# Row maxima of causal attention: the four diagonal tiles of a chunk as one piece, masked by VectorE

## The edit

Before, each of the 16 query tiles of a unit has one piece whose last 128 columns are the diagonal tile; a second matmul (L1497) adds a mask of -1e30 above the diagonal to those columns, as identity times mask in bfloat16. After it, the four diagonal tiles of a chunk form the first piece of the chunk: four matmuls of 128 columns, each with queries and keys of its own, into one bank. VectorE adds the mask, broadcast over the four tiles, writing 512 columns to SBUF (`causal`), and takes four maxima from there with one reduction, which waits for the addition to end. The bank is given free by the addition. The pieces left of the diagonal in the chunk's own block have 128, 256 and 384 columns. `pm` has a fifth column per tile for the diagonal maxima. The number of pieces stays 40 per unit.

```diff
 def max_pieces(i):
-    return [(qt, s, min(CH, (qt + 1) * P - CH * s)) for qt in range(TC * i, TC * i + TC) for s in range(i + 1)]
+    near = [(TC * i, i, CH)] + [(TC * i + a, i, a * P) for a in range(1, TC)]
+    return near + [(qt, s, CH) for qt in range(TC * i, TC * i + TC) for s in range(i)]
...
-        pm = arena_c[:, 4416:4544].rearrange("p (s t k) -> p s t k", s=2, k=CB)
+        pm = arena_c[:, 4416:4576].rearrange("p (s t k) -> p s t k", s=2, k=CB + 1)
+        causal = arena_c[:, 6912:7424].rearrange("p (t c) -> p t c", t=TC)
...
-            for dst, src in ((mask_qk, masks), (identb, ident[:, :])):
-                nc.vector.tensor_copy(dst, src)
             nc.vector.memset(pm, -3.0e38).then_inc(qk_scaled, 1)
...
-                        nc.vector.tensor_reduce(pm[:, v % 2, qt, s:s + 1], bank[n % SB][:, 0:w], X, ALU.max).then_inc(s1_read, 1)
+                        if k == 0:
+                            nc.vector.tensor_tensor(causal, bank[n % SB].rearrange("p (t c) -> p t c", t=TC),
+                                                    masks.unsqueeze(1).to_broadcast([P, TC, P]), ALU.add).then_inc(s1_read, 1)
+                            dve.wait_ge(s1_read, n + 1)
+                            nc.vector.tensor_reduce(pm[:, v % 2, qt:qt + TC, CB:CB + 1].rearrange("p t k -> p (t k)"), causal, X, ALU.max)
+                        else:
+                            nc.vector.tensor_reduce(pm[:, v % 2, qt, s:s + 1], bank[n % SB][:, 0:w], X, ALU.max).then_inc(s1_read, 1)
...
-                last = nc.tensor.matmul(out[:, 0:w], QS[0:KS_ROWS, u % RING, qt * P:(qt + 1) * P],
-                                        KS[0:KS_ROWS, u % RING, CH * s:CH * s + w], start=True, stop=True)
-                if CH * s + w == (qt + 1) * P:
-                    last = nc.tensor.matmul(out[:, w - P:w], identb, mask_qk, start=False, stop=True, skip_group_check=True)
+                if k == 0:
+                    for t in range(TC):
+                        r = slice((qt + t) * P, (qt + t + 1) * P)
+                        last = nc.tensor.matmul(out[:, t * P:(t + 1) * P], QS[0:KS_ROWS, u % RING, r], KS[0:KS_ROWS, u % RING, r],
+                                                start=True, stop=True)
+                else:
+                    last = nc.tensor.matmul(out[:, 0:w], QS[0:KS_ROWS, u % RING, qt * P:(qt + 1) * P],
+                                            KS[0:KS_ROWS, u % RING, CH * s:CH * s + w], start=True, stop=True)
                 last.then_inc(s1_ready, 1)
```

More of the change, by code:

```diff
@@ L238, in tower @@
         bvt = arena_b[:, 3456:3584]
-        mask_qk = arena_b[:, 3584:3648].bitcast(BF16)
         masks = arena_c[:, 5632:5760]
-        identb = arena_b[:, 3712:3776].bitcast(BF16)
         bqk = arena_b[:, 3776:3778]
```

## What the kernel has to compute

```python
# b = 2 batches, t = 2048 tokens, H = 8 heads, D = 16
logits = jnp.einsum('bhqd,bhkd->bhqk', q, k) * scale
causal = jnp.triu(jnp.ones((t, t), dtype=bool), 1)
logits = jnp.where(causal, -jnp.inf, logits)
attn = jax.nn.softmax(logits, axis=-1)
out = jnp.einsum('bhqk,bhkd->bhqd', attn, v)
```

## Baseline

| what | value |
|---|---|
| median of 3 runs | 1773.41 us |
| profiled execution | 1773.58 us |
| its span | 1771.6 us |
| its mean granted TensorE clock | 0.956 of full speed |
| TensorE busy over the span | 1649.8 us (93%) |
| VectorE busy | 940.9 us (53%) |
| ScalarE busy | 821.5 us (46%) |
| GpSimd busy | 232.8 us (13%) |

### Its profile

The page is one execution under the profiler, slowest core; times in us unless marked ns, Lnnn a source line. Parts: engine busy times, 40 slices in busy tenths (PEclk is TensorE's granted clock), DMA queues, the critical chain, the costliest instruction groups (busy, mean ns, idle before and its releaser), DMA issues.

```text
span 1771.6 us, 28685 instructions
## 1 busy us (share of the span) xinstructions
PE 1649.8 (93%) x9528; PEld 873.9 (49%) x9529; DVE 940.9 (53%) x1996; ACT 821.5 (46%) x1728; POOL 232.8 (13%) x410
## 2 busy tenths in 40 slices
PE   7999799998799948799999999998879999999999
PEld 4766456563788836233333333332544444444443
DVE  6446766242344434787887877782233444433443
ACT  5444333342344514236666666666524333343333
POOL 0000000006704245501111111111000000000000
PEclk9999999989899977679999999999979999999999
DMA  6000000231323212410101000002040222103200
GB/s 223 2 2 2 7 1 1 75 151 42 95 61 86 76 49 64 155 43 20 37 19 36 21 31 25 19 2 96 2 93 19 40 54 54 38 16 53 54 6 6
DMA packets 67249, 83.08 MB, mean 47 GB/s; under 512 B 9517, under 2 KB 51762, under 8 KB 65978
## 3 DMA queue, kind: packets, MB, share of 16 engines
q1 hardware_dynamic: 63042, 73.22, 14.5%
q0 software_dynamic: 4096, 8.40, 1.6%
HBM read 58.19 MB, written 23.20 MB: 46 GB/s over the span
## 4 chain that ended last, share of the span: by engine, by line
PE 80%; DVE 7%; issue 4%; POOL 4%; DMA 2%; ACT 2%; DVEq 1%; SPq 0%; ACTq 0%; POOLq 0%
PE high L1529 10%; PE low L1601 9%; PE low L1610 6%; PE high L1610 6%; PE low L1494 6%; PE low L1427 4%; PE high L1436 4%; PE high L1510 4%; DVE arena_c L927 3%; PE high L1601 3%; PE high L1342 2%; PE high L1537 2%; PE low L1510 2%; POOL arena_c L1170 2%; POOL xbuf L1163 2%
## 5 line engine op out<-in xcount | busy, mean ns | idle before, releaser
L927 DVE TENSOR_REDUCE arena_c<-low 128x1 f32<-128x512 f32 (+3 forms) x640 | 348.0, 599 | 88.3 <-PE low L1494 68.9
L969 DVE TENSOR_TENSOR arena_b<-arena_b,arena_a 128x512 f32<-128x512 f32 x256 | 177.0, 692 | 277.7 <-ACT arena_b L1140 267.4
L1128 ACT ACTIVATE arena_c<-high 128x512 f32<-128x512 f32 (+3 forms) x426 | 212.1, 542 | 76.7 <-PE high L1510 76.4
L1494 PE MATMUL low<-arena_a 96*128 96x512 bf16 (+3 forms) x640 | 234.4, 377 | 10.0 <-DMA arena_a<-qk_parts 6.8
L1140 ACT ACTIVATE arena_b<-low,arena_b 128x512 f32<-128x512 f32 x192 | 131.7, 687 | 206.9 <-PE low L1601 206.9
L1601 PE MATMUL low<-xnT,arena_a 128*128 128x512 f32 x384 | 196.7, 595 | 0.8 <-DVE arena_c L961 0.8
L1529 PE MATMUL high<-arena_c,arena_b 128*32 128x512 f32 (+3 forms) x1280 | 189.7, 540 | 3.9 <-DVE arena_c L894 3.9
L1128 ACT ACTIVATE arena_c<-low 128x512 f32<-128x512 f32 x214 | 116.1, 543 | 86.1 <-PE low L1510 86.1
L1510 PE MATMUL high<-arena_a 99*128 99x512 bf16 (+3 forms) x426 | 146.4, 350 | 5.2 <-ACT arena_c L1128 5.2
L1090 ACT ACTIVATE arena_b<-low,arena_b 128x128 f32<-128x128 f32 x320 | 91.2, 368 | 115.1 <-PE low L1427 115.1
L1494 PEld LDWEIGHTS low<-arena_a 96*128 96x128 bf16 x640 | 63.3, 99 | 162.4 <-DVE arena_c L927 116.2
(11 more groups left out here) (269 smaller groups left out, 2243.3 us busy)
## 6 DMA issues: line engine op xcount, KB each, us to landing
arena_a<-leaf_rows SPq DMA_DIRECT2D x8, 2048.0 KB, 14.9
arena_a<-in_w SPq DMA_DIRECT2D x4, 2048.0 KB, 18.9
qk_parts<-arena_b SPq DMA_DIRECT2D x16, 384.0 KB, 4.0
arena_a<-qk_parts SPq DMA_DIRECT2D x32, 192.0 KB
xbuf<-arena_b SPq DMA_DIRECT2D x2, 2560.0 KB, 21.5
arena_b<-xbuf SPq DMA_DIRECT2D x80, 64.0 KB
ybuf<-arena_b SPq DMA_DIRECT2D x80, 64.0 KB
arena_a<-qk_parts SPq DMA_DIRECT2D x32, 128.0 KB
```

The lines of the kernel that those rows point to most:

```text
L927: nc.vector.tensor_reduce(pm[:, v % 2, qt, s:s + 1], bank[n % SB][:, 0:w], X, ALU.max).then_inc(s1_read, 1)
L969: nc.vector.tensor_tensor(h, h, pbc[:, c % 2, k // KF, :], ALU.mult).then_inc(weighed, 1)
L1128: nc.scalar.activation(PT[n % WR][:, q0:CH], bank[SB + n % SB][:, q0:CH], ACT.Exp).then_inc(exp_done, 1)
L1494: last = nc.tensor.matmul(out[:, 0:w], QS[0:KS_ROWS, u % RING, qt * P:(qt + 1) * P], KS[0:KS_ROWS, u % RING, CH * s:CH * s + w], start=Tru ...
```

## Timing with the edit

Slower: a run takes 1.2% more time than it did.

The changed kernel takes 1792.11 us, median of 4 runs (1790.11 to 1799.56), against 1772.34 us for the kernel before: ratio 1.0117, 95% interval 1.0086 to 1.0149. It is slower by about 20 us. I had forecast 1778 us, in a range of 1766 to 1791 us.

What follows compares the result with a forecast made beforehand. The prediction took TensorE to bound 14 units nearly everywhere, VectorE their ends and the first two units. Its terms, 5.8 + 10 - 12 = +4 us, gave 1778 us, range 1766 to 1791 us.

Steps and rivals of the forecast that it cites:

- TensorE gives back 0.85 us per unit: In 14 units with maxima and scores, between their ends, removed mask products save perhaps 0.85 us per unit, 12 us.
- the columns of the scores stay the same: On TensorE, score columns stay unchanged, and four products of 128 columns should cost what one of 512 does, 0.22 us.
- The unit ends: At each of 14 unit ends the one-round first chunk stands on VectorE's chain: one chunk's 0.75 us paid, 10 us.
- The two units of maxima alone: In the first two units VectorE is the chain without a gap and pays its added work whole: 2 x 2.9 = 5.8 us.

## Afterwards

### Why the prediction was wrong

The forecast was 1778 us for a kernel that came out at 1792.11 us: 5.8 us for two units in which VectorE alone sets the pace, 10 us for the unit ends of the other 14, and 12 us given back by TensorE between them. What the runs show of each:

**The main cause, in three measured terms.** The kernel before without its 256 mask products took 1764.08 us in place of 1772.63 us: -8.5 us. With the new pieces in their new order too, still without any addition, it took 1775.51 us: +11.4 us. With the addition and the reduction that waits for it, the changed kernel took 1792.11 us: +16.6 us. They sum to +19.5 us; by the 95% intervals each is uncertain by 4 to 6 us. In the attention's stretch (from the first maxima product to the 2.27 us weighing of the last unit's first chunk, 503.9 us before) the same three terms are -6.0, +9.1 and +14.5 us, 17.6 of the 19.2 us between the two profiled executions. So the relief of TensorE is real, but the new order of the pieces costs more than it brings, and the addition comes on top unpaid.

**The step that failed: "TensorE gives back 0.85 us per unit", 12 us in all.** With the change's own pieces and no addition, a unit (one head of one batch) with scores and maxima together took 30.74 us against 30.70 us before: TensorE gave back nothing. With 0 in place of the 12 us, the other two terms of the sum, 5.8 and 10 us, come to 15.8 of the 17.6 us that the attention lost. The step was sized from two things, both too kindly. First, the chain of waits before puts 0.06 us on a mask product, and I took all of them in a unit but those of its end as saved. The Trainium skill has the same price in "TensorE: Matmul & The Clock Gate", section "Wait — 56ns, not 53.3ns?": about 55.8 ns from start to start for 128 columns at 2.4 GHz; the trace agrees with its 0.06 us. The price was right and the saving was not: without the products a unit went from 30.70 to 30.19 us, 0.51 us, since TensorE then came sooner to where it waits for VectorE (the reductions' share of the chain of waits rose from 6.4 to 13.2% in one unit). Second, I wrote that the columns of the scores stay the same and looked no further. They stay the same per unit, but not per round (in a round TensorE issues four maxima pieces, four score tiles and a weighing of values). The short pieces moved into a chunk's first round, and the later rounds hold four full pieces of 512 columns: six rounds of the ten in a unit, where before it was one. The starts of the weighing, once in each round, give the length of every round in us (read from the timelines of one unit with scores and maxima; one round of chunk c and number q is "c.q"; each distance ends with the weighing in the round that it is named after):

| kernel | 1.1 | 2.0 | 2.1 | 2.2 | 3.0 | 3.1 | 3.2 | 3.3 | 0.0 | 1.0 | unit |
|---|---|---|---|---|---|---|---|---|---|---|---|
| before | 4.74 | 3.18 | 2.78 | 3.07 | 2.74 | 2.78 | 3.33 | 2.61 | 2.56 | 2.91 | 30.70 |
| before, no mask products | 4.74 | 3.18 | 2.72 | 2.96 | 2.68 | 2.72 | 3.28 | 2.55 | 2.43 | 2.92 | 30.19 |
| new pieces, no addition | 4.87 | 3.03 | 2.83 | 3.03 | 2.85 | 2.82 | 3.33 | 2.55 | 2.72 | 2.71 | 30.74 |
| new pieces in the old order, no addition | 4.60 | 3.22 | 2.69 | 2.85 | 2.85 | 2.67 | 3.22 | 2.50 | 2.64 | 2.68 | 29.92 |
| changed | 4.88 | 3.02 | 2.83 | 3.03 | 2.85 | 2.83 | 3.33 | 2.55 | 2.72 | 3.42 | 31.46 |

From the second row to the third, seven rounds get longer and two shorter (2.0 and 1.0): 0.55 us per unit net, about what the mask products had brought. With the short pieces put back among the full ones, and still no addition (fourth row), the unit took 29.92 us and the kernel 1765.99 us. So the order is the cause and not the piece of four diagonal tiles. These two rows differ by the order alone. The new order has four full pieces in rounds 1.1, 2.1, 2.2, 3.1, 3.2 and 3.3, and each of these is longer, 0.90 us together, most of all 1.1 (4.87 against 4.60 us), where VectorE also has the sum of an output. The old order has four full pieces in 2.0 and 3.0: 2.0 is 0.19 us longer there, 3.0 is 2.85 us in both. The likely reason is the three banks: by the kernel's semaphores TensorE can be three pieces ahead of VectorE and no more, so what counts is the balance of each few pieces, and not that of the unit. That is argued from the chain of waits; no run had another number of banks.

**The unit ends: right in place and size.** I had put one addition of each unit on the path, 0.75 us. From the third row of the table to the last, one round alone differs: 1.0, by 0.71 us, the round behind the one that holds the first chunk's addition and the splitting of the maxima. With the addition left out there and kept in the other three chunks, the unit was 30.74 us again and the kernel took 1777.96 us. In the new order, in the units with scores, three additions of four hide in VectorE's idle time. That depends on the order: with the short pieces spread out, the additions took the unit from 29.92 to 31.12 us, 1.20 us.

**The two units of maxima alone: right, but the start costs more than they do.** Both together got 5.7 us longer, from 42.95 to 48.65 us, against 5.8 us forecast. By the second weighing of a first chunk, 808.43 us before and 816.85 us after, the loss is 8.4 us, where 5.8 and one unit end of 0.75 us were forecast. Part of the rest is TensorE's clock. The windows of the changed kernel (stretch, length, then busy time and count of TensorE, weight loads, VectorE, ScalarE and GpSimd, then the granted clock, DMA share and GB/s):

```profile
775.00:780.00 5.00, 4.92 (x14) 1.52 (x15) 4.97 (x10) 0.30 (x1) 0.00 (x0) 0.50 0.00 0
780.00:785.00 5.00, 4.55 (x18) 1.55 (x17) 4.83 (x13) 3.00 (x8) 1.15 (x4) 0.50 0.00 1
785.00:790.00 5.00, 5.00 (x15) 1.61 (x15) 1.58 (x4) 1.81 (x4) 0.04 (x1) 0.70 0.23 57
790.00:795.00 5.00, 5.00 (x37) 1.87 (x37) 4.43 (x10) 3.35 (x9) 1.06 (x4) 1.00 0.18 66
```

And of the kernel before:

```profile
775.00:780.00 5.00, 4.98 (x19) 1.93 (x18) 3.89 (x10) 3.04 (x7) 0.88 (x3) 0.73 0.01 2
780.00:785.00 5.00, 5.00 (x34) 2.15 (x32) 3.08 (x6) 2.48 (x7) 1.11 (x4) 1.00 0.23 70
```

The clock is at its lower level, 1.2 GHz (0.50), while VectorE sets the pace, and comes back to 2.4 GHz (1.00) between 785 and 790 us in place of 775 to 780 us. The first weighing falls into it and takes 3.79 us in place of 2.27 us. That is 1.5 of the 1.9 us that the start costs beyond the forecast; the rest wasn't taken apart. A slow first weighing isn't a mark of the addition: it took 4.02 us in the kernel before without mask products and 3.56 us in the changed kernel without its addition.

**What stays open.** The profiled execution loses another 1.6 us behind the attention, in code that didn't change. It doesn't seem to belong to the change: from the last unit's long weighing to the end it was 537.2 us before and 538.8 us in the changed kernel, but also 538.8 us in the fastest profile of all, of the new pieces in the old order without the addition, and 537.2 to 537.6 us in the five others. Its cause is open; the runs of the changed kernel lie up to 9 us apart. How much of the price of the order hangs on three banks, and how much on VectorE's other duties in a round, was not tried either.

### What to carry to other kernels

When two engines hand work over through a few banks, expect a relief of the engine that bounds a stretch to be worth its full price only if the other engine has slack within those few pieces (here 0.96 us of products taken out of a unit brought 0.51 us): compare the engines round by round, not over the stage. A regrouping that keeps every total can still cost as much as the work it removes (here 9 to 11 us, against 6 to 8.5 us brought by the products) by putting all short pieces into one round; keep short and long pieces mixed, above all where the consumer has other duties. And work added to an engine that is 80% busy may be free at most places and cost its whole length at one: leaving out the one addition in four that stood at the unit's end gave back 14.2 of 16.6 us, two of its sixteen places being at the start, where VectorE alone sets the pace and every addition costs.

### What the runs showed of the hardware

- Four products of 128 columns with weights of their own cost about what one of 512 does: 0.23 us per four where they follow others on the chain at the full clock (new pieces in the old order, no addition, at 1031.53 us), against 0.22 us.
- A reduction of 512 columns is 0.68 us long and adds 0.61 us to the chain behind others that it doesn't wait for; the reduction that waits for the addition before it adds 0.69 us and starts 0.02 us behind the addition's end. So the pair gives up some 0.08 us of overlap and little more; that the wait is the reason is likely, but no run has the pair without it. The Trainium skill says in "VectorE: DVE Perf Modes", section "The DRAIN you can't avoid", that a semaphore behind each of eight copies costs nothing extra. No run here has such copies; for a reduction that waits for the addition before it, the measured 0.69 against 0.61 us decides.
- Reading its operand from SBUF instead of PSUM made that reduction no faster: 688 ns from SBUF (128x4 from 128x512), 683 ns from PSUM (128x1 from 128x512).
